# Moving the second batch's self scores, the lag of the attention scores and one small product of the gated block

**Profile.** How to read it: one execution, slowest core, us unless ns; L and a number is a source line. 1 busy time by engine, 2 the same in 40 slices (tenths; PEclk the granted TensorE clock), 3 DMA queues, 4 the chain that set the end, 5 groups by cost and what they waited for, 6 DMA issues and landing times.

```text
span 110.8 us, 1939 instructions; the slowest of 8 cores (110.4 to 110.8 us)
## 1 busy us (share of the span) xinstructions
PE 97.9 (88%) x673; PEld 69.3 (63%) x673; DVE 77.9 (70%) x188; ACT 52.7 (48%) x108; POOL 45.6 (41%) x66
## 2 busy tenths in 40 slices
PE   4987898997898998999989999998999999999910
PEld 1325876786595653543537368775978979898700
DVE  1736899699979787884396970837985286737991
ACT  4956649943139565597665728281121323030200
POOL 6687874199000030000599400052556818450220
PEclk9999999999999999999999999999999999999997
DMA  2999379999809500000000000000000000000022
GB/s 33 155 254 296 94 236 280 165 257 235 226 29 278 107 7 0 0 4 0 10 0 0 0 6 0 0 0 0 0 3 0 0 9 0 0 0 0 0 95 95
DMA packets 7190, 7.96 MB, mean 72 GB/s; under 512 B 1557, under 2 KB 5415, under 8 KB 7181
## 3 DMA queue, kind: packets, MB, share of 16 engines
q1 hardware_dynamic: 6721, 7.35, 26.5%
q0 software_dynamic: 352, 0.45, 1.4%
q10 hardware_dynamic: 108, 0.05, 0.2%
HBM read 4.04 MB, written 0.52 MB: 41 GB/s over the span
## 4 chain that ended last, share of the span: by engine, by line
PE 51%; DVE 20%; issue 10%; POOL 6%; DMA 5%; ACT 3%; POOLq 1%; SPq 1%; DVEq 0%; ACTq 0%
PE o_bank L507 8%; DVE row_max L1011 6%; PE s_bank L494 6%; DMA x2t<-in_x2t 5%; PE m_bank L474 5%; POOL qk_room L1397 4%; PE x_bank L381 3%; PE m_bank L559 3%; PE o_bank L381 3%; PE x_bank L390 3%; PE s_bank L390 2%; DVE qf L1069 2%; PE o_bank L531 2%; PE x_bank L458 2%; PE s_bank L602 2%
## 5 line engine op out<-in xcount | busy, mean ns | idle before, releaser
L1011 DVE TENSOR_REDUCE row_max<-m_bank 128x2 f32<-128x512 f32 x32 | 20.8, 687 | 3.5 <-PE m_bank L474 3.1
L792 ACT ACTIVATE probs<-s_bank 128x512 f32<-128x512 f32 x29 | 16.8, 598 | 6.3 <-PE s_bank L494 6.3
L474 PE MATMUL m_bank<-k_stack,q_stack 97*128 97x256 bf16 x64 | 12.4, 275 | 1.2 <-DVE row_max L1011 1.1
L494 PE MATMUL s_bank<-q_stack,k_stack 100*128 100x256 bf16 x58 | 11.0, 276 | 1.6 <-ACT probs L792 1.6
L507 PE MATMUL o_bank<-probs,v_ones 128*32 128x256 f32 x128 | 10.0, 390 | 0.0
L1388 POOL TENSOR_TENSOR state_in<-far_in,mod_n 128x512 f32<-128x512 f32 (+1 forms) x4 | 4.1, 1054 | 10.9 <-DVE mod_n L1083 10.9
L494 PEld LDWEIGHTS s_bank<-q_stack,k_stack 100*128 100x128 bf16 x58 | 3.9, 97 | 7.4 <-ACT probs L792 4.2
L419 PE MATMUL o_bank<-warm 128*128 128x512 bf16 x17 | 6.9, 582 | 1.9 <-DVE warm L1177 1.4
L1397 POOL TENSOR_TENSOR qk_room<-qk_room 128x448 f32<-128x448 f32 (+2 forms) x6 | 5.4, 903 | 7.5 <-DVE qk_room L1112 7.4
L474 PEld LDWEIGHTS m_bank<-k_stack,q_stack 97*128 97x128 bf16 x64 | 5.0, 99 | 3.4 <-DVE row_max L1011 2.2
L1397 POOL TENSOR_TENSOR qk_room<-qk_room,v_self 128x384 f32<-128x384 f32 (+3 forms) x8 | 5.9, 743 | 2.6 <-DVE v_self L1112 1.4
(11 more groups left out here) (286 smaller groups left out, 268.4 us busy)
## 6 DMA issues: line engine op xcount, KB each, us to landing
q_stack<-qk_room SPq DMA_DIRECT2D x12, 128.0 KB, 3.7
k_stack<-qk_room SPq DMA_DIRECT2D x9, 128.0 KB, 3.2
x2t<-in_x2t SPq DMA_DIRECT2D x2, 258.0 KB, 6.2
xt<-in_xt SPq DMA_DIRECT2D x2, 258.0 KB, 6.9
wg<-in_wg SPq DMA_DIRECT2D x1, 512.0 KB
out<-result SPq DMA_DIRECT2D x4, 128.0 KB, 1.8
k_stack<-qk_room POOLq DMA_DIRECT2D x3, 128.0 KB, 3.3
soma_room<-in_wq SPq DMA_DIRECT2D x1, 256.0 KB, 3.9
```

The lines of the kernel that those rows point to most:

```text
L474: last = mm(dst[:, T * t:T * t + T], q_stack[b][rows, slot(h), blk(t)], k_stack[b][rows, slot(h), :], start=True, stop=True)
L494: last = mm(dst[:, T * k:T * k + T], k_stack[b][rows, slot(h), blk(k)], q_stack[b][rows, slot(h), :], start=True, stop=True)
L792: fn(probs[:, h % 8, :, :], halves(bank_of[f"a{h}", b]), ACT.Exp, scale=SCALE).then_inc(probs_ready.sem, 1)
L1011: v.reduce_max(row_max[b][:, :, h], halves(bank_of[f"m{h}", b]), AX.X).then_inc(max_ready.sem, 1)
```

**Old kernel.**

| what | value |
| --- | --- |
| median time (lowest of the runs) | 112.71 us (112.67 us) |
| time of the profiled execution | 112.64 us |
| its span in the trace | 110.8 us on the slowest core, 110.4 to 110.8 us on the eight |
| PE busy | 97.9 us, 88% |
| DVE busy | 77.9 us, 70% |
| ACT busy | 52.7 us, 48% |
| GpSimd (POOL) busy | 45.6 us, 41% |
| chain that ended last | PE 51%, DVE 20%, issue 10%, POOL 6%, DMA 5%, ACT 3% |

**Task.**

```python
# block 1: attention of 16 heads (16 columns each)
q = (seq2 + b_self) @ Wq + bq
k = concat([seq1 + b_prev, seq2 + b_self]) @ Wk + bk
v = concat([seq1, seq2]) @ Wv + bv
score_prev = einsum('bhqd,bhkd->bhqk', q, k[:, :, :256]) * SCALE     # masked by the length
score_self = (q * k[:, :, 256:]).sum(-1, keepdims=True) * SCALE      # one per row and head
w = softmax(concat([score_prev, score_self], -1))
x = x + (w[..., :-1] @ v[:, :, :256] + w[..., -1:] * v[:, :, 256:]) @ Wo + bo
# block 2: gated moving averages
ctx = causal_ema(x, tau_ctx)
gated = x * sigmoid(concat([x, ctx]) @ Wg.T + bg)
h1 = gelu(x @ Wn1.T + bn1)                                           # 64 columns
mod = 0.5 + sigmoid(h1 @ Wn2.T + bn2)                                # 16 columns, one per time constant
temporal = sum_d(causal_ema(gated * mod[..., d], tau_d) * blend_w[d])
out = (gelu(x @ Wsoma.T + bsoma) * sigmoid(temporal @ Wtemp.T + btemp)) @ Wout.T
x = x + layernorm(out) * gamma + beta
```

**Patch.** The self scores of b = 1 run behind the eighth maximum (n = 7) instead of behind the thirteenth (n = 12), and their bank is o0 instead of x0; ACT copies them before the first rows of maxima instead of after two other copies. LAG is 15 instead of 14; the transposition of the second half of the maxima of b = 0 stays at n = 19, and ACT's copy of it comes one head earlier in its order. In block 2 PE computes `hidden(1)` after `near(0, 2)` and `near(0, 3)` instead of before them. No instruction is added or taken away.

```diff
-LAG = 14
+LAG = 15
...
-                ("top0", 0, x_bank[0], (top_t_ready, 0, 1)), ("self", 1, x_bank[0], (self_score_ready, 1, 1)),
+                ("top0", 0, x_bank[0], (top_t_ready, 0, 1)), ("self", 1, o_bank[0], (self_score_ready, 1, 1)),
...
                 if n >= LAG:
                     s = n - LAG
                     scores(s // H, s % H)
-                    if s == 5:
+                    if s == 4:
                         top_rows(0, 1)
...
                         product_of, b, ns, ks = after_max[n]
                         product_of(b, ns, ks)
-                    if n == 12:
+                    if n == 7:
                         self_of(1)
...
             near(0, 0)
             near(0, 1)
-            hidden(1)
             near(0, 2)
             near(0, 3)
+            hidden(1)
             far(0)
             modulators(1)
...
             self_values(0)
+            self_scores(1)
             top_copy(0, 0)
             key_values(0)
-            self_scores(1)
             for h in range(H):
                 weights(0, h)
                 if h == 1:
                     self_values(1)
-                if h == 5:
+                if h == 4:
                     top_copy(0, 1)
                     self_weights(0)
```

**Predicted.** The prediction took DVE to bound the first thirteen maxima, PE most of what follows, and later a wait chain alternating between PE, DVE and POOL. It summed 112.7 - 0.55 (attention) - 0.28 (block 2) = 111.9 us, range 111.1 to 112.7 us.

**Effect.** Faster: a run takes 0.99% less time than it did.

The changed kernel takes 111.84 us against 112.83 us (medians of 7 runs each); the ratio is 0.9901, with a 95% interval from 0.9871 to 0.993. The predicted 111.9 us was 0.06 us off.

A forecast was written before the change was run, and what follows sets the result against it.

The forecast's parts named there:

- Self scores into idle time: Loop over the heads: 0.63 of the self scores' 0.79 us vanishes in PE's idle time; 0.16 us delays the ninth maximum.
- What came through of it: Loop over the heads: 0.55 us of the self scores' 0.79 us comes through to the end of attention.
- the gain appears gradually: Loop over the heads: gain grows where PE has one maximum and one quarter product less to do beside the scores.
- The lag: First scores: LAG 15 holds their old start, as one maximum and one quarter product, 0.23 and 0.36 us, run ahead.
- Block 2: Near products 2 and 3 fill PE's wait for x1t; gain 0.28 us, DVE's wait for the second modulators.
- The other side: Scores paced by ACT: longer lag costs 0.23 + 0.36 us, no self-score time returns; 113.0 us, no separate chance given.

**Why the prediction was right, and where a step was not.**

The main cause of the 1% is PE work moved into time in which PE waited: in the loop over the heads the second batch's self scores, together with a lag longer by one step, and in block 2 two near products, which now run ahead of the Wn1 product. In the traces they are worth 0.65 us in the loop over the heads (from the first maximum to the second attention output product 51.85 us before, 51.20 us after, on the cores on which the transfer of the first rows of maxima came in time) and 0.39 us in block 2 (from there to the first temporal sum, 15.53 to 15.14 us). With the Wn1 product moved alone the second stretch was 15.14 us and the first unchanged; with the self scores and the longer lag alone it was the other way round. Together 1.04 us, against 0.99 us between the medians.

That the time came out 0.06 us from the forecast is in part luck. The forecast counted a gain of 0.83 us from 112.7 us; the gain was 0.99 us, and the kernel before took 112.83 us in these runs. Both terms of the gain were sized too small, and the higher start made up for it.

- Self scores into idle time. The prediction let 0.63 of their 0.79 us vanish in PE's wait for the ninth maximum, and the rest delay a maximum that DVE takes up later anyway. That held in its effect: DVE took the ninth maximum up at 28.1 us on core 0 in both kernels, and PE's wait for DVE fell from 1.1 to 0.3 us. The delay itself was 0.36 us (27.03 to 27.39 us), not 0.16 us: PE started the self scores at 26.50 us, 0.1 us into its idle time, since it waited for their input, a product of DVE, and the ninth maximum followed 0.89 us behind their start, not 0.79 us.
- What came through of it. The prediction put 0.55 us, 0.65 us were measured: a term sized a little too small. That the gain appears gradually held: on core 0 the first scores came 0.19 us earlier, the tenth to sixteenth 0.28 us, and from the nineteenth on all came 0.67 us earlier, counted from the first maximum.
- The lag. Here a step failed. The prediction had LAG 15 hold the first scores at about their old start and named no limit but PE's own order. They came 0.19 us earlier (10.93 and 10.74 us after the first maximum), just behind the landing of the transfer of the first rows of maxima, which comes some 10.7 us after the first maximum in every kernel on nearly every core. With the self scores moved and the lag left at 14, PE reached the first scores too early and waited some 0.4 us for that transfer, with the next maximum stuck behind them in its order: only 0.24 us were left in the trace, and the ratio of the times was 1.0016. With the longer lag alone the kernel was 0.15 us longer in the same stretch. So the two edits of the loop are worth -0.24 and +0.15 us apart and -0.65 us together: the lag puts a maximum and a quarter of a projection's product where the wait for the transfer would have been.
- Block 2. The prediction counted 0.28 us, DVE's wait for the second modulators, as the gain; 0.39 us were measured, and they came by another way in part. DVE began the modulators 0.35 us earlier (8.42 and 8.07 us after the output product), but their first two operations then took 0.28 and 0.83 us instead of 0.67 and 0.29 us, so the next product on DVE (near product 4) came 0.21 us earlier. In both kernels the long one of the two ran beside a sum of POOL that had begun before it, and ended 0.15 us behind that sum. The rest of the 0.39 us is a later sum on POOL, 0.97 us before and 0.80 us after. In both kernels it ended 0.40 us after DVE's `gated` product, which had begun before it and ran beside it. The Trainium skill's page "SBUF — State Buffer", section "SBUF: two separate sides", says that VectorE and GpSimd share a pair of ports as an exclusive lock, held for a whole instruction, so that the later one fully blocks; one case of this is a VectorE instruction with two SBUF inputs, as this product is, against a GpSimd one that reads SBUF. The trace agrees as far as it goes: the sum ends 0.40 us after the DVE product's end in both kernels, and a sum of its size takes 0.52 us in the second batch. No run takes the product away from beside the sum, so that the lock is the cause is argued, not shown.
- The other side. The prediction feared 113.0 us if ACT paced the scores and the longer lag cost 0.59 us. With the lag alone the first scores did start 0.59 us later (10.93 to 11.52 us), but the loop won back all but 0.15 us of it; that PE then has less to do beside the scores is the likely reason.

The slowest core takes something back. On one core in eight of the profiled execution of the changed kernel the transfer landed 0.6 us late, and that core kept nothing of the loop's gain (51.81 us). With the self scores and the longer lag alone another core lost it in the same way (51.98 us), and the ratio there, 0.9956, is a smaller gain than 0.65 us in 112.67 us (0.9942), though that value lies within its interval. In the executions without a trace the slowest core takes something back as well: with the self scores moved alone the median core was 0.1 us shorter than before (110.4 against 110.5 us) and the slowest 0.2 us longer (111.0 against 110.8 us). That late landings make this difference is argued, not shown, and they may not be all of it: with the Wn1 product alone, where nothing ahead of the first scores was changed, the median core was 0.35 us shorter and the slowest only 0.1 us.

**What to carry to other kernels.**

An engine's idle time before a wait is room for work that is on the path elsewhere, if its inputs are ready there and its output has a free bank. But whatever is taken off an in-order engine brings its next wait nearer: find what lands next, here a transfer, and let other ready work come ahead of it, because an early arrival blocks everything behind it. Two edits that each show nothing alone can be the two halves of one gain, so test them together before dropping either.

**What the runs showed of the hardware.**

The landing of the transfer of the first rows of maxima into the operand of the scores, counted from the first maximum, differs by less than 0.1 us over most cores and all six kernels (10.64 to 10.72 us for the most part), but on single cores it came later, at 10.85, 11.30, 11.50 and 10.86 us in four of the six profiled executions. The transfer is 27 packets. On core 0 of the changed kernel all of them start 1.50 to 1.76 us after ACT began to issue it; on the two latest cores nine of the 27 start only from 2.04 and from 2.27 us on, one behind the other, while no packet of the transfer takes longer than 40 ns. The lateness is thus in when these packets start. (In the case at 10.86 us all packets ended in time, by 1.76 us, so it has another source.) On the two latest cores the DMA engines were busy 94% and 86% of the first microsecond behind its issue (from 30 us) and 37% and 36% of the next. The Trainium skill's page "DMA: Bandwidth & Descriptors", section "Issuing engines are not separate DMA queues", says that transfers started by different engines run on the same 16 DMA engines and interleave. The trace doesn't settle that this is what held the nine packets back: on core 4 of the kernel before the shares were 90% and 41%, and the transfer landed at the usual 10.69 us.
